# The norm ahead of a SwiGLU FFN done in two halves, with constant TensorE products placed in four gaps

## The diff under test

The norm ahead of the FFN is computed for row tiles 0 to 3 and then for tiles 4 to 7. The first half's variance comes inside the loop over the projection (at n = 6); tile 6's residual add comes inside the rounding of X's first group, tile 7's and the second half's norm behind it. Group 2's and 3's scales are computed after group 1's rounding. The 36 constant products become 20, with 5, 8 and 8 more between X's first turns and gate_up, and 130 behind the last expert tile. Ahead of the first sequence, the copies of its slot numbers and weights precede the wait for the expert stores, and the load of its rows follows the second gather.

```diff
 # ScalarE
-                late_root(0)
-                late_rows(0, range(2, TT))
+                    if n == TT - 2:
+                        late_root(0, halves[0])
+                late_rows(0, (2, 3))
...
                 x_evac(0)
+                late_root(1, halves[1])
                 act.preload_act_table_set("silu_and_others")
+                late_rows(1, halves[1])
                 magnitude(1, XQ[:, w:2 * w], XW[:, 0:w])
 # TensorE
+            def identities(n, bank):
+                for _ in range(n):
+                    pe.matmul(PS[:, bank, 0:P], ident[:, :], ident[:, :], start=True, stop=True)
...
             second_layer(TILES - 1)
+            identities(130, 0)
             pe.wait_ge(s_one, 1 + 16 * 2 * NB)
...
                 project(TT - 1)
-                for _ in range(36):
-                    pe.matmul(PS[:, 3, 0:P], ident[:, :], ident[:, :], start=True, stop=True)
+                identities(20, 3)
...
                 F["trp"].inc(x_tile_turn(1, 4, D))
+                identities(5, 3)
                 gate_up(0)
+                identities(8, 7)
                 F["trp"].inc(x_tile_turn(2, 5, 0))
+                identities(8, 7)
 # VectorE: late_norm(i, last, own) becomes late_variance(i, last, rows),
 # late_scale(i, rows) and late_own(dst, rows), each on the rows given
-                    if n >= 3:
+                    if n == 6:
+                        late_variance(0, late_statistics("rr", n - 3), halves[0])
+                    elif n >= 3:
                         late_statistics("rr", n - 3)
-                proj_add(TT - 2)
-                late_statistics("rr", TT - 3)
-                proj_add(TT - 1)
-                late_statistics("rr", TT - 2)
-                late_norm(0, late_statistics("rr", TT - 1), 2)
+                late_scale(0, halves[0])
+                late_own(X, (0, 1))
...
-                quant_x(0, lambda: maxima_x(2))
+                def sixth():
+                    proj_add(TT - 2)
+                    late_statistics("rr", TT - 3)
+
+                F["mp"].wait(dve, b, TT - 1)
+                quant_x(0, sixth)
+                proj_add(TT - 1)
+                late_statistics("rr", TT - 2)
+                late_variance(1, late_statistics("rr", TT - 1), halves[1])
+                x_low(0)
+                late_scale(1, halves[1])
+                quant_x(1, lambda: maxima_x(2))
                 scales_x(2)
                 maxima_x(3)
-                x_low(0)
-                quant_x(1, lambda: scales_x(3))
+                scales_x(3)
 # GpSimd: fetch(b) is now fetch_slots(b) (the copies to posb and svb)
 # and then fetch_rows(b) (the load of Xin)
-            pool.wait_ge(C["sta"].sem, 16 * ((TILES + 1) // 2))
-            pool.wait_ge(C["stb"].sem, 16 * (TILES // 2))
-            pool.wait_ge(C["py"].sem, 1)
...
+            pool.wait_ge(C["py"].sem, 1)
+            fetch_slots(0)
+            F["cp"].wait(pool, 0, 1)
+            pool.wait_ge(C["sta"].sem, 16 * ((TILES + 1) // 2))
+            pool.wait_ge(C["stb"].sem, 16 * (TILES // 2))
             pool.wait_ge(s_room, 1)
-            fetch(0)
-            F["cp"].wait(pool, 0, 1)
             for n in range(2 * TT):
                 gather(n)
+                if n == 1:
+                    fetch_rows(0)
```

More of the change, by code:

```diff
@@ L272, in transformer @@
             **{f"gat{g}": 16 * 4 for g in range(4)}, xin=16, cp=1, svc=1, y1=TT, y2=TT,
-            ve=1, rs=2, nm=1, vel=2, rsl=4, nml=2, zn=TT, xn=1, xw=TT, xa=TT - 2 + TT // 2, xd=2 + TT // 2, x2=1, vm=1, trp=4 + 2, xt=4 + 2, xl=TT - 3, xlo=TT - 1,
+            ve=1, rs=2, nm=1, vel=3, rsl=6, nml=3, zn=TT, xn=1, xw=TT, xa=TT - 2 + TT // 2, xd=2 + TT // 2, x2=1, vm=1, trp=4 + 2, xt=4 + 2, xl=TT - 3, xlo=TT - 1,
             qkp=8, qka=8, qkv=8, vp=TT, vv=TT, **{f"stk{k}": NP // NB * STK - (0 if k else KST) for k in range(NB)}, kst=KST, mrow0=16 * 2 * NU // 2, mrow1=16 * 2 * NU // 2,
@@ L281, in transformer @@
         F = {k: Flow(sem("f_" + k), v) for k, v in flows.items()}
-        CHAIN, AHEAD = 76, 13
+        CHAIN, AHEAD = 82, 13
         F["ahead"].per = AHEAD
@@ L507, in _, with fetch_rows, fetch_slots @@
                         Xm[k % 3][:, a, :], None, x_mid[:, :], bass.IndirectOffsetOnAxis(idx[:, SA * k + a:SA * k + a + 1], 0)), by=16)
-            pool.wait_ge(C["sta"].sem, 16 * ((TILES + 1) // 2))
-            pool.wait_ge(C["stb"].sem, 16 * (TILES // 2))
-            pool.wait_ge(C["py"].sem, 1)
             def fetch(b):
+                fetch_slots(b)
+                fetch_rows(b)
+            def fetch_rows(b):
                 F["xin"].inc(pool.dma_start(
                     Xin, x_mid.rearrange("(n p) d -> p n d", p=P)[:, bass.ds(b * TT, TT), :]), by=16)
+            def fetch_slots(b):
                 F["cp"].inc(pool.tensor_copy(posb[:, :, :], posy[:, bass.ds(b, 1), :, :].rearrange("p o k t -> p (o k) t")))
@@ L731, in evac_o, with late_root @@
                     F["ov"].inc(act.activation(OP[:, p, :], PS[:, 7, :], ACT.Copy))
-                def late_root(i):
+                def late_root(i, rows):
+                    g = slice(rows[0], rows[-1] + 1)
                     F["vel"].wait(act, b, i + 1)
-                    F["rsl"].inc(act.activation(ll[:, :], vl[:, :], ACT.Ln))
+                    F["rsl"].inc(act.activation(ll[:, g], vl[:, g], ACT.Ln))
                     F["rsl"].wait(act, b, 2 * i + 1)
-                    F["rsl"].inc(act.activation(yl[:, :], ll[:, :], ACT.Exp, scale=-0.5))
+                    F["rsl"].inc(act.activation(yl[:, g], ll[:, g], ACT.Exp, scale=-0.5))
                 def late_rows(i, rows):
@@ L741, in late_rows @@
                     for t in rows:
-                        F["xa"].inc(act.activation((OB if i else X)[:, t, :], R2[:, t, :], ACT.Identity, scale=rl[:, t:t + 1], bias=nl[:, t:t + 1]))
+                        F["xa"].inc(act.activation((OB if i == 2 else X)[:, t, :], R2[:, t, :], ACT.Identity, scale=rl[:, t:t + 1], bias=nl[:, t:t + 1]))
                 qk_evac(b, 0, range(4, 8))
@@ L841, in sequence @@
                     qk_evac(b, 1, (1, 2))
-                late_root(1)
+                late_root(2, range(TT))
                 if more:
                     qk_evac(b, 1, (3,))
-                late_rows(1, range(4, TT))
+                late_rows(2, halves[1])
             ahead_root(0, 0)
@@ L1599, in late_statistics, with late_variance, late_scale, late_own @@
                     return dve.bn_stats(stl[:, t, :], R2[:, t, :])
-                def late_norm(i, last, own, ahead_units=((), ())):
+                def late_variance(i, last, rows):
                     link(last)
-                    for t in range(TT):
+                    for t in rows:
                         ins = dve.bn_aggr(mvl[:, t, :], stl[:, t, :])
                     link(ins)
-                    F["vel"].inc(dve.tensor_scalar(vl[:, :], mvl[:, :, 1], LN_EPS, None, ALU.add))
-                    qk_low(b, 1, ahead_units[0])
+                    g = slice(rows[0], rows[-1] + 1)
+                    F["vel"].inc(dve.tensor_scalar(vl[:, g], mvl[:, g, 1], LN_EPS, None, ALU.add))
+                def late_scale(i, rows):
+                    g = slice(rows[0], rows[-1] + 1)
                     F["rsl"].wait(dve, b, 2 * i + 2)
[L1610 to L1619, removed]
+                    link(dve.tensor_tensor(tl[:, g], yl[:, g], yl[:, g], ALU.mult))
+                    link(dve.tensor_tensor(tl[:, g], tl[:, g], vl[:, g], ALU.mult))
+                    link(dve.tensor_scalar(tl[:, g], tl[:, g], -0.5, 1.5, ALU.mult, ALU.add))
+                    link(dve.tensor_tensor(rl[:, g], tl[:, g], yl[:, g], ALU.mult))
+                    F["nml"].inc(dve.scalar_tensor_tensor(nl[:, g], mvl[:, g, 0], -1.0, rl[:, g], ALU.mult, ALU.mult))
+                def late_own(dst, rows):
+                    for t in rows:
+                        F["xd"].inc(dve.tensor_scalar(dst[:, t, :], R2[:, t, :], mvl[:, t, 0:1], rl[:, t:t + 1],
                                                       ALU.subtract, ALU.mult))
@@ L1764, in sequence @@
                 ffn_add(TT - 1)
-                late_norm(1, late_statistics("dr", TT - 1), TT // 2, ((2,), (3,)) if more else ((), ()))
+                late_variance(2, late_statistics("dr", TT - 1), range(TT))
+                if more:
+                    qk_low(b, 1, (2,))
+                F["xa"].wait(dve, b, TT - 2)
+                late_scale(2, range(TT))
+                if more:
+                    qk_low(b, 1, (3,))
+                late_own(OB, halves[0])
                 assert links[0] == CHAIN, links
```

## The computation

```python
# layer 0: state scan, then top-2 of 8 experts; each followed by x = layernorm(x + f(x))
def _L1_attn_ref(z, ...):          # z: 4 x 1024 x 256, 16 heads of 16
    zn = layernorm(z) * ln_w + ln_b
    q, k, v = split(zn @ W_qkv + b_qkv)
    return z + softmax(q k^T / 4) v @ W_proj + b_proj

def _L1_ffn_ref(x, w_gate, w_up, w_down):     # 256 -> 704 -> 256
    gate, y = fp4_linear(x, w_gate), fp4_linear(x, w_up)
    return fp4_linear(silu(gate) * y, w_down)
# fp4_linear rounds x and w to FP4 in blocks of 16 (scale = max|x| / 6), then multiplies

x = layernorm(x + _L1_attn_ref(x, ...))
x = layernorm(x + _L1_ffn_ref(x, ...))
```

## Where the time went without the edit

| | us |
|---|---|
| median of 3 runs | 1663.95 (1661.17 to 1665.40) |
| profiled execution, its own time | 1662.2 |
| its span | 1660.4 |
| mean granted TensorE clock | 0.966 of full |
| PE busy | 1520.8 (92%) |
| DVE busy | 1294.4 (78%) |
| ACT busy | 918.6 (55%) |
| POOL busy | 291.9 (18%) |

### Its profile

One profiled execution on the slowest core, in us unless ns is written; L12 is line 12 of the kernel. 1 busy time (PEld: TensorE's weight loads), 2 busy tenths in 40 slices (PEclk: granted clock), 3 DMA queues, 4 the chain that ended last, 5 costly groups with the idle time before them and its releaser, 6 DMA issues.

```text
span 1660.4 us, 28734 instructions
## 1 busy us (share of the span) xinstructions
PE 1520.8 (92%) x10902; PEld 962.5 (58%) x10902; DVE 1294.4 (78%) x2481; ACT 918.6 (55%) x1398; POOL 291.9 (18%) x383
## 2 busy tenths in 40 slices
PE   5977999999299999799999979999998999999886
PEld 2747899999153334785433368643336764333675
DVE  3585566543369998897999989799997979999596
ACT  1212344444137887344788834568884355888532
POOL 0063233220411120301112021111110310000030
PEclk9988999999599999899999999999999999999998
DMA  4125878776233220003421000232200022220000
GB/s 141 52 77 168 257 247 256 247 249 200 90 58 75 53 43 8 1 1 67 90 53 43 8 1 1 64 79 52 53 15 1 1 49 54 40 40 3 1 1 26
DMA packets 80308, 123.10 MB, mean 74 GB/s; under 512 B 13657, under 2 KB 55898, under 8 KB 80170
## 3 DMA queue, kind: packets, MB, share of 16 engines
q1 hardware_dynamic: 70794, 93.46, 21.5%
q0 software_dynamic: 9376, 27.80, 5.7%
HBM read 76.84 MB, written 18.61 MB: 57 GB/s over the span
## 4 chain that ended last, share of the span: by engine, by line
PE 74%; DVE 16%; ACT 5%; issue 3%; DMA 1%; POOL 1%; SPq 0%; DVEq 0%; ACTq 0%; POOLq 0%
PE PS L1096 15%; PE PS L1049 13%; PE PS L973 8%; PE PS L961 7%; PE PS L1082 6%; DVE MX L1630 6%; PE PS L1205 4%; PE PS L1215 4%; PE PS L1019 3%; PE PS L1033 2%; PE PS L911 2%; PE PS L1166 2%; PE PS L1239 1%; DVE OT L1484 1%; PE PS L950 1%
## 5 line engine op out<-in xcount | busy, mean ns | idle before, releaser
L1630 DVE TENSOR_REDUCE MX<-PS 128x1 f32<-128x512 f32 x1024 | 635.1, 684 | 29.5 <-PE PS L1049 25.4
L763 ACT ACTIVATE Pb<-PS 128x1024 f32<-128x1024 f32 x512 | 519.3, 1025 | 122.5 <-PE PS L1082 119.4
L1049 PE MATMUL PS<-Ks,Qs 48*128 48x512 f32 x1024 | 386.5, 454 | 1.6 <-DVE MX L1630 0.9
L1082 PE MATMUL PS<-Qs,Ks 50*128 50x512 f32 x1024 | 360.5, 451 | 0.0
L1096 PE MATMUL PS<-Pb,V 128*32 128x256 f32 x4096 | 320.5, 390 | 0.5
L1049 PEld LDWEIGHTS PS<-Ks,Qs 48*128 48x128 f32 x1024 | 160.1, 184 | 203.8 <-DVE MX L1630 138.1
L1096 PEld LDWEIGHTS PS<-Pb,V 128*32 128x32 f32 x4096 | 83.9, 108 | 164.3 <-ACT Pb L763 109.7
L1082 PEld LDWEIGHTS PS<-Qs,Ks 50*128 50x128 f32 x1024 | 143.9, 185 | 24.0 <-ACT Pb L763 19.8
L973 PE MATMUL PS<-Pb,OT 128*128 128x256 f32 x624 | 141.0, 379 | 0.0
L961 PE MATMUL PS<-Ks,Qs 128*128 128x256 f32 x936 | 127.4, 294 | 6.3 <-DVE Ks L1506 4.8
L961 PEld LDWEIGHTS PS<-Ks,Qs 128*128 128x128 f32 x936 | 119.6, 196 | 8.7 <-DVE Ks L1506 5.8
(11 more groups left out here) (296 smaller groups left out, 2105.7 us busy)
## 6 DMA issues: line engine op xcount, KB each, us to landing
Pb<-W SPq DMA_DIRECT2D x78, 512.0 KB
y_slot<-V SPq DMA_DIRECT2D x39, 256.0 KB
Qs<-Qh SPq DMA_DIRECT2D x128, 64.0 KB, 2.3
Ks<-Kh SPq DMA_DIRECT2D x120, 64.0 KB, 2.3
V<-b SPq DMA_DIRECT2D x39, 128.0 KB
XT<-x_mid POOLq DMA_DIRECT2D x4, 1024.0 KB, 6.6
out<-Pb POOLq DMA_DIRECT2D x4, 1024.0 KB, 6.7
OT<-xT SPq DMA_DIRECT2D x2, 1024.0 KB, 6.5
```

Of the source, the lines that this page charges most:

```text
L763: F["ex"].inc(act.activation(weights_of(n), PS[:, 2 * (n % 2):2 * (n % 2) + 2, :], ACT.Exp, scale=0.25))
L1049: F["slp"].inc(pe.matmul(PS[:, slot_bank(i), :], Qs[rows, p % NB, t * P:(t + 1) * P], Ks[rows, p % NB, kh * HALF:(kh + 1) * HALF], start=T ...
L1082: ins = pe.matmul(PS[:, 2 * (n % 2) + a, :], Ks[rows, p % NB, kt * P:(kt + 1) * P], Qs[rows, p % NB, qh * HALF:(qh + 1) * HALF], start=Tru ...
L1630: F["sld"].inc(dve.tensor_reduce(MX[:, p % 2, a, t, kh:kh + 1], PS[:, slot_bank(i), :], AX.X, ALU.max))
```

## On the chip

The kernel needs nearly the same time, 0.45% less.

| | before | after |
|---|---|---|
| median, us | 1662.07 of 7 runs (1661.17 to 1665.40) | 1655.51 of 7 runs (1651.57 to 1658.06) |
| ratio, 95% interval | | 0.9955 (0.9944 to 0.9966) |
| span of the profiled execution | 1660.4 | 1652.8 |
| PE busy | 1520.8 | 1549.2 |
| DVE busy | 1294.4 | 1294.7 |

The kernel became faster by 6.6 us; 9.5 us were forecast. The forecast time, 1654.5 us, is closer than that: it was counted down from 1663.95 us, the median of three runs, and the median of all seven runs of the kernel before is 1.9 us lower. The page of the kernel after, in the same slices: TensorE and its clock are up in the eleventh slice, and VectorE's busy time in total is the same.

The account below looks back on a forecast made before the run. The prediction took each FFN stage's start to be bound by VectorE and the first gate and up product; 8 + 1 + 0.4, about 9.5 us off 1663.95, gave 1654.5 us, range 1647 to 1661.

Parts of the forecast that it names:

- X's first half earlier: Start of each FFN stage: X's first half no longer waits for the last four tiles; first block maxima about 3 us sooner.
- 2.0 us a stage from an idle time of 2.22 us: Four FFN stages: moved work fills VectorE's 2.22 us idle and short waits around it; 2.0 us a stage, 8 us for four.
- The six small norm operations: Norm ahead of the FFN: the split's second set of six operations adds about 1.2 us to VectorE, at 0.2 us each.
- A faster product isn't collected: First gate and up product: full clock gives back 3 us, mostly not collected, as VectorE still has X's rounding and ends last.
- The clock ahead of the first sequence (1 us): Behind the experts: 130 constant products, some 30 us; if the clock holds through sparse transposes, first projections save 2 us, 1 counted.
- The earlier copies of the slots (0.4 us): Ahead of the first sequence: two copies taken before the wait for the stores bring the last gather 0.4 us sooner.
- The other side: FFN stages: GpSimd's later rounding stretches VectorE's first roundings; each stage loses 1.5 us, time 1670; slower by over 0.3%: 0.05.

## Afterwards

### Why the prediction was right, and where its steps were off

**The main cause.** The change takes 6.6 us off (1662.07 to 1655.51 us, ratio 0.9955, interval 0.9944 to 0.9966) because X's first half is normalised and rounded before the last row tiles are done, together with a loop of constant TensorE products that got shorter so that X's turn isn't held up. Both are needed. The new order with the old 36 products and no others took 1663.98 us (1.0004, 0.9995 to 1.0012). The new order with no constant products at all took 1655.38 us (0.9945, 0.9929 to 0.9961), the same as the whole change within the intervals. So of the constants, the cut ahead of X's turn is what matters, and no gain of the 130 that were added behind the experts, nor of the 5, 8 and 8 around the first gate and up product, could be measured: without the 5, 8 and 8 it was 1654.63 us, without the 130 it was 1654.15 us, each with an interval of some 2.5 us to either side. In the old order the 36 had ended 22.3 us behind the end of attention and the turn began at 23.7 us; the new order has X ready at 19.7 us, and there they are in the way. The cut in the old order was not tried; by those two numbers nothing waited for the products there. The new order is itself several moves (the norm in halves, tile 6's and 7's adds among the roundings, the scales of the last two groups behind them), and they were only tried together, so how much each brings is open.

**X's first half earlier.** The prediction said that the first block maxima come about 3 us sooner. They came 14.8 us behind the end of attention instead of 18.4, so 3.6 us.

**2.0 us a stage from an idle time of 2.22 us.** The prediction took 2.0 us a stage, as the moved work was to fill VectorE's 2.22 us of idle time ahead of the first multiply and the short waits around it. The sum for four stages, 8 us, came out near: the first multiplies moved by 8.4 us, the eighth by 9.0. But the term was built on a stage that not all were like. The prediction read one FFN stage, in which the first product ran at half clock (1.2 GHz) for 6.8 us and VectorE stood idle for 2.22 us until it was done. In the kernel before this was so in the first and third sequence (granted clock 0.55); in the second and fourth the product had 1.00 (2.4 GHz) and 4.1 us, and VectorE went from the last rounding of X straight to the multiply. The change brought 3.2 to 3.3 us where the clock had been down and 0.9 us where it had not. The 0.9 us are the short waits: ahead of the first multiply VectorE's idle time went from 6.5 to 5.3 us there, and from 8.6 or 8.8 to 5.3 us in the other two. The six small norm operations that the split adds were priced at 1.2 us a stage; they are busy for 0.94 us, so that step was near. So the 2.0 us fitted no single stage and was right on average by luck: the two kinds happened to be two and two. The clock fell or held in the same code of one execution, with the same 36 products ahead of it. The Trainium skill, TensorE: Matmul & The Clock Gate, section "What's actually happening", says that the monitor behind the clock runs free of the kernel, so that the point of change moves; the four stages are compatible with that, and no run here shows it by itself.

**A faster product isn't collected.** The prediction said that most of the time which the first product wins at full clock would be lost again, as VectorE would end last. This step was right, and it is the heart of the case. In the new order VectorE has work until 30.3 us, while the product, started at 21.9 us, is done at 26.0 us. With every constant left out the product took 5.7 to 6.9 us and the first multiply moved by 0.1 us. In the old order the slow product was on the path in two stages of four: with the 5, 8 and 8 alone added to the kernel before, all four ran at full clock and the time fell by 3.0 us (0.9982, 0.9974 to 0.9991). The added constants and the new order remove the same loss, and only one of the two can be paid for it.

**What the prediction left out.** It gave no price to the cut from 36 to 20, the one part of the constants without which the new order brings nothing: 36 products left in the way cost 8.6 us (1663.98 against 1655.38 us with none). The prediction knew these products from a row of 50 records that starts at 1267.73; the whole loop is 72 records from 1265.28, and takes 8.20 us.

**The clock ahead of the first sequence (1 us).** The 130 products were to hold the clock until the first projections. This step failed. They kept the clock at 1.00 for 29 us, but then TensorE stood idle for 3.13 us until ScalarE had the first tile ready, and the clock fell while eight tiles were turned one by one at ScalarE's pace. The first projections ran at half clock as before: from the root of the norm to the first projection's result 12.56 us, before 12.57. The second result came 15.36 us after the root instead of 14.33. Kernels with the new order and without the 130 had 14.08, 14.95 and 15.41 us there, so this scatter comes without them too and isn't theirs. Constant products between the turns did not keep the clock up either (0.67 in those four microseconds), but they left an idle time of 3.16 us ahead of the turns; whether this wait or the turns bring the clock down stays open.

**The earlier copies of the slots (0.4 us).** Two copies on GpSimd, taken ahead of its wait for the expert stores, were to bring the last gather 0.4 us sooner. This failed too: the last gather started 22.83 us behind the last store before and 22.80 us behind it after. The last store of the experts and GpSimd's first work behind it, before:

```profile
418.99 0.36 SPq L421 DMA_DIRECT2D y_slot<-V  x1
...
421.39 0.96 POOL L515 DMA_DIRECT2D XT<-x_mid  x1 [35.09 <-DMA y_slot<-V]
```

and after:

```profile
419.32 0.36 SPq L421 DMA_DIRECT2D y_slot<-V  x1
...
422.17 0.98 POOL L528 DMA_INDIRECT Qh<-y_slot,posb  x1 [35.20 <-DMA y_slot<-V]
```

From the issue of the store to GpSimd's first work it is 2.40 us before, where that is a plain load, and 2.85 us after, where it is a gather by slot numbers; five more kernels with the new order have 2.84 or 2.85 us there, and the kernel before with the 5, 8 and 8 has 2.41 us. That eats the 0.4 us. The order of GpSimd's waits changed with it, so it isn't shown that the gather itself is the reason. From the last add of the experts to the root of the norm it took 29.63 us before and 29.84 us after. The end of the first attention, counted from that add, moved from 238.77 to 239.79 us. This 1.0 us, and 0.3 us by which the add itself came later, are what the span has less than the 9.0 us of the stages. Neither can be put down to the change for certain: the stretch from the add took 238.8 us in both kernels with the old order and 239.8 us in the two that have the new order and just the 130 products there, but 238.5, 239.6 and 240.1 us in three with the new order and none, which differ in nothing ahead of that point.

**The other side.** GpSimd's rounding, which now starts later, was to slow VectorE's first roundings to a loss of 1.5 us a stage. In the third sequence the steps between the first four multiplies are 8.72, 8.70 and 8.19 us after and 8.78, 8.72 and 8.19 before, so nothing of it came; in the second sequence the first step even fell from 9.12 to 8.72 us. One meeting of the two was even taken away. Before (GpSimd first, then VectorE):

```profile
1279.69 1.53 POOL L577 TENSOR_TENSOR Pb<-X,qin 128x512 f32<-128x512 f32 x1 [3.06 <-DVE qin L1711]
...
1280.34 1.43 DVE L1484 SCALAR_TENSOR_TENSOR Pb<-Pb 128x512 f32<-128x512 f32 x1
...
1281.81 0.69 DVE L1486 SCALAR_TENSOR_TENSOR Pb<-Pb,qsc 128x512 f32<-128x512 f32 x1
```

and after:

```profile
1274.40 0.69 DVE L1506 SCALAR_TENSOR_TENSOR Pb<-Pb 128x512 f32<-128x512 f32 x1
...
1276.60 1.06 POOL L582 TENSOR_TENSOR Pb<-X,qin 128x512 f32<-128x512 f32 x1 [44.25 <-DVE qin L1736]
...
1277.10 0.59 DVE L1734 TENSOR_SCALAR qsc<-qmx 128x32 f32<-128x32 f32 x1
```

An operation on 512 elements a partition took 1.43 us beside GpSimd and 0.69 us alone; now GpSimd meets a small one, which takes 0.59 us instead of 0.17. That gives back 0.3 us a stage ahead of the first multiply. The Trainium skill, Perfetto Trace Analysis, section "Optimizing Scalar/DVE Operations", says that GpSimd and VectorE share a read port of SBUF; both traces agree.

### What to carry to other kernels

When a stage repeats, read the wait that you mean to remove in every repeat before you multiply it: here it was 2.2 us in two of four and nothing in the other two. When work is moved so that something is ready earlier, look at what stands in line ahead of its consumer; a filler that ended 1.4 us before the data came becomes the bottleneck once the data come 4 us sooner. Fillers that hold TensorE's clock pay only where the product behind them is on the path, and the cheaper cure can be to give the next engine other work to do meanwhile. Before a filler is blamed or praised for the clock, look for the idle time that it leaves: here 3.13 us stood between the 130 products and the work that they were to help.

### What the runs showed of the hardware that was not expected

- TensorE's clock fell to half although 29 us of dense products stood ahead of the stretch (1.00 in 440 to 448, 0.80 in 448 to 456): TensorE was idle for 3.13 us behind them and then turned tiles with short waits between. It fell too where each of three transposes in four had a product behind it (0.67 in 452 to 456), behind 3.16 us of idle time.
- The same code behind the same 36 products had the product after it at half clock in two sequences and at full clock in the other two of one execution.
- GpSimd's first work behind the wait for a store started 0.45 us later where it was a gather by indices (2.85 us from the store's issue) than where it was a plain load (2.40 us); the order of the waits ahead of it differed too.
